# Theta and phi from one 128-wide product, and the next image's g after this image's scores

### What does this kernel compute?

```python
xf = x.reshape(B, Cc, N)                                  # B 16, Cc 256, N 512, CI 64
theta = einsum('oc,bcn->bno', theta_w, xf) + theta_b      # theta_w: 64 x 256
phi   = einsum('oc,bcn->bon', phi_w, xf) + phi_b[:, None]
g     = einsum('oc,bcn->bno', g_w, xf) + g_b
attn  = softmax(einsum('bno,bom->bnm', theta, phi), axis=-1)
y     = einsum('bnm,bmo->bno', attn, g)
z     = batch_norm(einsum('co,bno->bcn', w_w, y) + w_b)
x     = z.reshape(B, Cc, H, W) + x
t     = layer_norm(tokens(x))
q, k, v = split(t @ w_qkv + b_qkv)     # then attention with 16 heads, then 8 experts
```

### What does the change do?

The weights of theta and phi stand beside each other in one 128-column operand, so that one product gives theta on partitions 0 to 63 and phi on partitions 64 to 127 of one PSUM bank. ScalarE writes three tiles of 64 partitions (theta's high part, phi's high part, and phi's high part again from the upper to the lower partitions) where it wrote two of 128; VectorE writes the two remainders, each from one half of the partitions to the other. The g product of the next image goes behind this image's scores on TensorE, and the copy of it behind this image's maxima on VectorE. Two loads of a bias and four small weight copies of the preparation go.

```diff
-            (keep.theta_b[0:CI, :], w.theta_b.rearrange("(p a) -> p a", a=1)),
-            (keep.theta_b[CI:P, :], w.theta_b.rearrange("(p a) -> p a", a=1)),
-            (keep.phi_b[0:CI, :], w.phi_b.rearrange("(p a) -> p a", a=1)),
-            (keep.phi_b[CI:P, :], w.phi_b.rearrange("(p a) -> p a", a=1)),
+            (keep.tp_b[0:CI, :], w.theta_b.rearrange("(p a) -> p a", a=1)),
+            (keep.tp_b[CI:P, :], w.phi_b.rearrange("(p a) -> p a", a=1)),
...
         @block.tensor
         def _(pe):
-            def theta_phi_g(b, slot, loads):
-                xb = xs[slot]
+            def theta_phi(b, slot, loads):
                 pe.wait_ge(x_loaded[slot], 16 * loads)
-                if isinstance(b, int) and b in (1, 2):
+                if b in (1, 2):
                     pe.wait_ge(s.thetaphi_read, 2 * b)
-                for i, wt in enumerate((keep.theta_wT, keep.phi_wT)):
-                    if past(b, 3):
-                        if i == 0:
-                            pe.wait_ge(s.v_ready, 2 * (b - 3) + 1)
-                        else:
-                            pe.wait_ge(s.qk_read, 4 * (b - 2))
-                    for k in range(KC):
-                        mm = pe.matmul(side_ps[:, THETA_PHI_BANKS[i], :], wt[:, k, :], xb[:, k, :],
-                                       start=(k == 0), stop=(k == KC - 1))
-                    mm.then_inc(s.thetaphi_done, 1)
+                if past(b, 3):
+                    pe.wait_ge(s.v_ready, 2 * (b - 3) + 1)
+                    pe.wait_ge(s.qk_read, 4 * (b - 2))
+                for k in range(KC):
+                    mm = pe.matmul(side_ps[:, TP_BANK, :], keep.tp_wT[:, k, :], xs[slot][:, k, :],
+                                   start=(k == 0), stop=(k == KC - 1))
+                mm.then_inc(s.thetaphi_done, 1)
+
+            def g_values(b, slot):
                 if past(b, 1):
                     pe.wait_ge(s.g_ready, b)
...
             def step(b, slot, loads, more):
                 if more:
-                    theta_phi_g(b + 1, (slot + 1) % XS, loads + (slot + 1) // XS)
+                    theta_phi(b + 1, (slot + 1) % XS, loads + (slot + 1) // XS)
                 scores(b, slot)
+                if more:
+                    g_values(b + 1, (slot + 1) % XS)
                 if past(b, 1):
                     norm_transposed(b - 1, 2 * b + 4 if more else 2 * B)
...
         @block.scalar
         def _(act):
             def theta_phi(b, slot):
-                for i, (bias, to) in enumerate(((keep.theta_b, th[slot]), (keep.phi_b, ph[slot]))):
-                    act.wait_ge(s.thetaphi_done, 2 * b + i + 1)
-                    nc.scalar.activation(to[:, :], side_ps[:, THETA_PHI_BANKS[i], :], ACT.Identity, bias=bias[:, 0:1])\
-                        .then_inc(s.thetaphi_high, 1)
+                act.wait_ge(s.thetaphi_done, b + 1)
+                nc.scalar.activation(th[slot][0:CI, :], side_ps[0:CI, TP_BANK, :], ACT.Identity,
+                                     bias=keep.tp_b[0:CI, 0:1]).then_inc(s.thetaphi_high, 1)
+                nc.scalar.activation(ph[slot][CI:P, :], side_ps[CI:P, TP_BANK, :], ACT.Identity,
+                                     bias=keep.tp_b[CI:P, 0:1]).then_inc(s.thetaphi_high, 1)
+                nc.scalar.activation(ph[slot][0:CI, :], side_ps[CI:P, TP_BANK, :], ACT.Identity,
+                                     bias=keep.tp_b[CI:P, 0:1]).then_inc(s.thetaphi_high, 1)
...
             def theta_phi(b, slot):
-                dve.wait_ge(s.thetaphi_high, 2 * b + 1)
-                nc.vector.scalar_tensor_tensor(th[slot][CI:P, :], side_ps[CI:P, THETA_PHI_BANKS[0], :],
-                                               keep.theta_b[CI:P, 0:1], th[slot][CI:P, :].bitcast(F32),
-                                               ALU.add, ALU.subtract).then_inc(s.thetaphi_read, 1)
-                dve.wait_ge(s.thetaphi_high, 2 * b + 2)
-                nc.vector.scalar_tensor_tensor(ph_low[slot][0:CI, :], side_ps[0:CI, THETA_PHI_BANKS[1], :],
-                                               keep.phi_b[0:CI, 0:1], ph[slot][0:CI, :].bitcast(F32),
-                                               ALU.add, ALU.subtract).then_inc(s.thetaphi_read, 1)
+                dve.wait_ge(s.thetaphi_high, 3 * b + 1)
+                nc.vector.scalar_tensor_tensor(th[slot][CI:P, :], side_ps[0:CI, TP_BANK, :], keep.tp_b[0:CI, 0:1],
+                                               th[slot][0:CI, :].bitcast(F32), ALU.add, ALU.subtract)\
+                    .then_inc(s.thetaphi_read, 1)
+                dve.wait_ge(s.thetaphi_high, 3 * b + 3)
+                nc.vector.scalar_tensor_tensor(ph_low[slot][0:CI, :], side_ps[CI:P, TP_BANK, :], keep.tp_b[CI:P, 0:1],
+                                               ph[slot][CI:P, :].bitcast(F32), ALU.add, ALU.subtract)\
+                    .then_inc(s.thetaphi_read, 1)
...
                 if more:
                     theta_phi(b + 1, (slot + 1) % XS)
+                maxima(b)
+                if more:
                     read_g(b + 1, (slot + 1) % XS)
-                maxima(b)
```

More of the change, by code:

```diff
@@ L253, in _ @@
             for k in range(KC):
[L254 to L257, removed]
+                for i in range(2):
+                    nc.vector.tensor_copy(keep.tp_wT[:, k, i * CI:(i + 1) * CI],
+                                          ps[:, 0, (i * KC + k) * CI:(i * KC + k + 1) * CI])
                 nc.vector.tensor_copy(keep.g_wT[:, k, :], ps[:, 0, (2 * KC + k) * CI:(2 * KC + k + 1) * CI])
@@ L327, in project @@
         side_ps = m.psum("side_ps", [P, 3, 512])
-        THETA_PHI_BANKS, UT_BANKS, QK_BANKS, V_BANKS = (0, 1), (2, 0), (1, 2, 0, 1), (0, 2)
+        TP_BANK, UT_BANKS, QK_BANKS, V_BANKS = 0, (2, 0), (1, 2, 0, 1), (0, 2)
         g_ps = g_bank[:, 0:NB * CI].rearrange("p (m o) -> p m o", o=CI)
@@ L406, in theta_phi_g @@
                     for k in range(KC):
-                        mm = pe.matmul(g_ps[:, t, :], xb[:, k, t * P:(t + 1) * P], keep.g_wT[:, k, :],
+                        mm = pe.matmul(g_ps[:, t, :], xs[slot][:, k, t * P:(t + 1) * P], keep.g_wT[:, k, :],
                                        start=(k == 0), stop=(k == KC - 1))
@@ L504, in step @@
                     values(b - 1, 1)
-            theta_phi_g(0, 0, 1)
+            theta_phi(0, 0, 1)
+            g_values(0, 0)
             steps(step)(pe)
@@ L1829, in conv_attention_experts @@
                 early = named(
-                    theta_wT=m.sb("theta_wT", [P, KC, P]), phi_wT=m.sb("phi_wT", [P, KC, P]),
-                    g_wT=m.sb("g_wT", [P, KC, CI]), theta_b=m.sb("theta_b", [P, 1]), phi_b=m.sb("phi_b", [P, 1]),
+                    tp_wT=m.sb("theta_phi_wT", [P, KC, P]),
+                    g_wT=m.sb("g_wT", [P, KC, CI]), tp_b=m.sb("theta_phi_b", [P, 1]),
                     wzT=m.sb("wzT", [P, C]), z_shift=m.sb("z_shift", [P, KC]),
```

### What does the profiler show before the change?

The page is one execution under the profiler, slowest core; times in us unless marked ns, Lnnn a source line. Parts: engine busy times, 40 slices in busy tenths (PEclk is TensorE's granted clock), DMA queues, the critical chain, the costliest instruction groups (busy, mean ns, idle before and its releaser), DMA issues. The chain is left out here.

```text
span 1979.2 us, 34096 instructions
## 1 busy us (share of the span) xinstructions
PE 1812.9 (92%) x12221; PEld 1300.6 (66%) x12221; DVE 1281.3 (65%) x3962; ACT 1002.7 (51%) x1810; POOL 868.8 (44%) x1329
## 2 busy tenths in 40 slices
PE   5999999977999999999999858899999999999995
PEld 3677777752444444444444448798988888988985
DVE  4566666647888888888888779455555545555553
ACT  1555555532667666666666543444444545444430
POOL 3455555553444444444444232344444444444521
PEclk9999999987999999999999869899999999999997
DMA  2266666674445454454554221233333333232366
GB/s 71 94 216 218 218 216 218 214 255 142 138 133 149 138 151 140 136 150 137 149 140 130 97 96 22 64 65 65 68 69 67 75 64 86 43 86 45 49 168 218
DMA packets 181696, 247.41 MB, mean 125 GB/s; under 512 B 29197, under 2 KB 144406, under 8 KB 175383
## 3 DMA queue, kind: packets, MB, share of 16 engines
q1 hardware_dynamic: 155604, 210.74, 34.7%
q0 software_dynamic: 24576, 33.57, 10.3%
q10 hardware_dynamic: 1348, 0.93, 0.2%
HBM read 127.20 MB, written 117.44 MB: 124 GB/s over the span
## 5 line engine op out<-in xcount | busy, mean ns | idle before, releaser
L1188 DVE CUSTOM_DVE_ANT_0 sums_seen<-s_ps,future 128x512 bf16<-128x512 f32 (+3 forms) x1024 | 451.8, 486 | 100.5 <-PE s_ps L946 93.7
L1147 ACT ACTIVATE prob<-s_ps 128x512 f32<-128x512 f32 x640 | 367.3, 604 | 238.5 <-PE s_ps L962 236.4
L1355 POOL TENSOR_SCALAR_AFFINE_SELECT prob<-prob 128x256 f32<-128x256 f32 (+1 forms) x640 | 231.1, 363 | 355.6 <-ACT prob L1147 351.5
L1511 POOL DMA_INDIRECT acc<-out,rows x128 | 202.1, 1579 | 414.2 <-DVE out L1757 404.2
L1573 PE MATMUL out_ps<-w_part,h_part 128*128 128x256 f32 x3072 | 366.3, 280 | 10.9 <-DVE out_part L1754 10.4
L1555 PE MATMUL h_ps<-exT_part,w_part 128*128 128x512 f32 x1536 | 365.0, 397 | 11.2 <-issue 5.9
L1573 PEld LDWEIGHTS out_ps<-w_part,h_part 128*128 128x128 f32 x3072 | 358.9, 190 | 12.5 <-DVE out_part L1754 11.8
L1555 PEld LDWEIGHTS h_ps<-exT_part,w_part 128*128 128x128 f32 x1536 | 290.3, 191 | 74.8 <-DVE exT_part L1705 6.2
L1630 ACT ACTIVATE h_raw<-h_ps,b 128x512 f32<-128x512 f32 x256 | 176.6, 690 | 321.3 <-issue 221.4
L1729 DVE TENSOR_TENSOR h_part<-h_raw,h_part 128x512 fp32r<-128x512 f32 x256 | 176.5, 693 | 183.8 <-ACT h_part L1630 183.4
L946 PE MATMUL s_ps<-k_stack,q_stack 96*128 96x512 bf16 (+3 forms) x1024 | 252.5, 308 | 22.4 <-PEq L298 10.0
(11 more groups left out here) (206 smaller groups left out, 2363.8 us busy)
## 6 DMA issues: line engine op xcount, KB each, us to landing
qk_dram<-qk_parts SPq DMA_DIRECT2D x64, 384.0 KB, 3.4
q_stack<-qk_dram SPq DMA_DIRECT2D x32, 768.0 KB, 6.3
k_stack<-qk_dram SPq DMA_DIRECT2D x32, 768.0 KB, 8.7
qk_dram<-qk_parts SPq DMA_DIRECT2D x64, 256.0 KB, 3.4
v_dram<-v_out SPq DMA_DIRECT2D x16, 1024.0 KB, 5.9
v<-v_dram SPq DMA_DIRECT2D x16, 1024.0 KB, 5.7
w_raw<-in_W SPq DMA_DIRECT2D x16, 1024.0 KB, 5.9
x_in<-in_x SPq DMA_DIRECT2D x16, 512.0 KB, 6.7
```

What stands on the lines that cost most here:

```text
L1147: nc.scalar.activation(prob[:, j % SLOTS, f, :], s2_ps[:, (j * FILLS + f) % 2, :], ACT.Exp, scale=DK ** -0.5).then_inc(s.e_done, 1)
L1188: last = nc.vector.tensor_tensor_reduce(spare[2 * bank + n][:, 0:size], s1_ps[:, bank, col:col + size], keep.future[:, N - size:N], 1.0, M ...
L1355: nc.gpsimd.affine_select(out=block, in_=block, compare_op=ALU.is_ge, fill=0.0, base=0, pattern=[[0, len(cols)], [1, P]][2 - len(block.sha ...
L1511: pool.indirect_dma_start(out=keep.acc[:, :], out_offset=bass.IndirectOffsetOnAxis(ap=rows[slot][:, G * g + i:G * g + i + 1], axis=0), in_ ...
```

### How long did it take before?

| | before |
|---|---|
| median of 3 runs | 1982.86 us (1982.07 to 1986.67) |
| profiled execution, its own time | 1981.02 us |
| span of the profile | 1979.2 us |
| busy over the span: TensorE, VectorE, ScalarE, GpSimd | 92%, 65%, 51%, 44% |
| one image in the middle of the projection (252.6 to 277.0 us) | 24.40 us, of which TensorE busy 23.06, VectorE 15.09, ScalarE 12.48, GpSimd 13.85 |
| the same stretch | granted TensorE clock 1.00, DMA share 0.64 |

### Faster or slower?

The edit cost 1.6% of the run time.

The changed kernel takes 2017.92 us (median of 4 runs, 2012.57 to 2019.80) against 1983.20 us (median of 4 runs). It is slower by about 35 us by the medians, where 3 us less were forecast; the ratio of the runs is 1.0165, 95% interval 1.0143 to 1.0187. The profiled execution took 2019.31 us, its span is 2017.3 us, 38.1 us more than before.

What follows compares the result with a forecast made beforehand. It took the steady projection step as bound by exponentials waiting for ScalarE's normalisation, so zero gain there; 2.5 us once in the first image and 0.5 us from fewer loads gave 1982.9 - 3.0 = 1979.9 us, between 1976.0 and 1984.5.

Steps and rivals of the forecast that it cites:

- the exponentials start when ScalarE has finished the normalisation: Steady projection step: exponentials start at 259.05, when ScalarE ends normalising the image before, a chain the change leaves untouched.
- the saved product becomes idle time of TensorE: Steady projection step: the product of 1.88 us taken off TensorE per image turns into waiting, some 3 us instead of 1.3.
- the gain of a steady step is therefore zero: Steady projection step: scores start 3.8 us earlier, but exponentials still wait for the normalisation, so the gain is zero.
- the strongest way to the other side: Projection: idle TensorE's granted clock falls, costing 0.6 us in each of 15 steps, 1989 us; slower by over 0.3% had 0.11.
- ScalarE's third tile is free: Steady projection step: the tile costs 0.69 us more and ends near 256.4, still ahead of the normalisation at 257.06.
- A gain of 2.5 us in the first image: First image, no normalisation ahead: maxima set the exponentials, and tiles, remainders and second product end at 43.3 against 45.86.
- 0.5 from two loads fewer: Preparation: with two loads fewer it may start 0.5 us earlier.

### Why was the prediction wrong?

The prediction was 1979.9 us, between 1976.0 and 1984.5; the measured time is 2017.9, with 0.11 given to slower. The main cause of the outcome: with the second product gone and g's products behind the scores, TensorE waits 3.0 us in each step instead of 1.3, and its granted clock falls from 1.00 (2.4 GHz) to 0.50 (1.2 GHz) in every step of the projection. The transposed probabilities then take 3.67 us instead of 1.97 and the queries 4.30 instead of 3.06, 2.9 us a step on average over 15 steps, 43.7 us, less 3.7 us won in the first image. Filling both waits with products that nobody reads brought the changed kernel back to 1982.99 us, 1.0004 of the time before; the same kind of products put where TensorE does not wait left it at 2020.08.

Point by point:

- That the exponentials start when ScalarE has finished the normalisation, which nothing in the change touches: right. They still start there; from the theta product to the exponentials it is 6.74 us after and 6.64 before.
- That the saved product becomes idle time of TensorE: right in size. The two waits are 1.30 and 1.72 us, 3.0 in all, as the prediction put it.
- That the gain of a steady step is therefore zero: this step failed. It took idle time on TensorE as free. The wait itself costs next to nothing (with the products joined and g left ahead of the scores, steps with waits of 1.3 and 1.7 us in which the clock held took 24.5 us, against 24.4 before), but here the products that follow it ran at half the clock, and they stand on the chain that sets the step. The loss was 2.9 us a step.
- The clock was named as the strongest way to the other side, but with 0.6 us a step, for which no row was given, and 1989 us: mis-sized by a factor of five.
- That ScalarE's third tile is free: right to 0.1 us a step. With the clock held up by filling both waits, a step takes 24.5 us against 24.4.
- A gain of 2.5 us in the first image, and 0.5 from two loads fewer: the way was right. The profile has 2.35 us in the image's own chain, and its first product starts 1.38 us earlier (30.36 against 31.74). The forecast's working had a slip here: from 40.3 us, three tiles of 0.69 and a remainder of 0.74 end at 43.1 and not 43.3, a gain of 2.8 us.

The trace before held a first price of a fall. In its last step, where no next image's products run, TensorE waits 4.79 and then 1.17 us:

```profile
405.54 1.50 PE L430 MATMUL side_ps<-ident,ln_u 128*128 128x128 f32 x8 [4.79 <-ACT ln_u L526]
408.21 3.67 PE L461 MATMUL conv_ps<-ident,conv_prob 128*128 128x128 f32 x16 [1.17 <-ACT conv_prob L533]
411.54 3.67 PE L442 MATMUL side_ps<-ln_uT,wq 128*128 128x512 f32 x12
```

The transposed probabilities take 3.67 us and the queries 3.67, where the steady step has 1.97 and 3.06: 2.3 us for one fall. The granted clock was 0.50 from 407.0 to 411.9 us. The rows give what a fall costs; they do not show that waits of 1.3 and 1.7 us would bring one in every step.

The two parts of the change do not add up. With only g moved the kernel took 1981.04 us (0.9991 of before, interval 0.9981 to 1.0001); with only the products joined, g left ahead of the scores, it took 1989.67 (1.0044); with both 2017.92 (1.0165). With the products joined, the clock fell in 4 of 14 full steps when the scores were the last work ahead of the wait, and in all 14 when g's products were, with the same waits of 1.3 and 1.7 us. Nor does the length of a wait alone decide: the kernel before waited 1.34 us once in a step and its clock fell in none of 14 full steps, and in the changed kernel with only its second wait filled with products that nobody reads, a first wait of 1.31 us was still followed by a fall in 3 of 14 steps. That it is the clock is shown, and that filling the waits holds it up; what makes it fall in some steps and hold in others is not.

The Trainium skill, page TensorE: Matmul & The Clock Gate, section "HAM oscillation — how this bites in real kernels", describes a loop that waits once in each pass and so starts every pass at the lower clock. This trace agrees that a loop can pay for the fall in every pass: the clock was 0.50 from 230 to 235 us, and so in each step. It differs in the wait: the page's loop waits some 3 to 5 us at a time for a DMA, while here TensorE waits for ScalarE, 1.30 and 1.72 us with 1.09 us of transpositions between, and the clock falls inside the second of these waits.

### What carries over to other kernels?

Work taken off TensorE ahead of a wait is not free of consequences even where TensorE is not the limit there: look at what runs right after the wait, and find in the trace before a place where the same instructions ran at the lower clock; it gives a first price (here 2.3 us, where 2.9 were measured). Where such work must go, check the granted clock by windows of a microsecond, not by its mean over the span, which moved here only from 0.967 to 0.941. To test for the clock, fill the wait with products that nobody reads, and place the same products elsewhere as a control.

### What did the runs show of the hardware?

One fall lasted from about 3.4 to 7 us and cost 1 to 2.9 us: in the changed kernel the clock was at 0.51 over 229.1 to 236.0 us, and a step was 2.9 us longer; with the products joined and g left ahead of the scores it was at 0.51 over 265.9 to 269.4, and a step with a fall took 26.1 us against 24.5; with only the second wait filled with products that nobody reads it was at 0.50 over 161.2 to 164.5, and such steps took 25.4 to 25.6 us. The changed kernel settled at a step of 27.30 us, the same from 229.87 to 393.67 us, six steps in a row, and with 1.4 us of products that nobody reads put between the keys and the attended values it settled at 27.3 again, with a shorter fall. Why is left open.
